# A selective scan in phases: two states over all 192 tokens instead of eight states over 64

**Profiler page.** One profiled execution on the slowest core, in us unless ns is written; L12 is line 12 of the kernel. 1 busy time (PEld: TensorE's weight loads), 2 busy tenths in 40 slices (PEclk: granted clock), 3 DMA queues, 4 the chain that ended last, 5 costly groups with the idle time before them and its releaser, 6 DMA issues.

```text
span 1387.4 us, 17266 instructions
## 1 busy us (share of the span) xinstructions
PE 1085.8 (78%) x6088; PEld 448.6 (32%) x6088; DVE 1101.9 (79%) x1374; ACT 827.4 (60%) x1537; POOL 834.2 (60%) x571
## 2 busy tenths in 40 slices
PE   2427777979888797979888797979888787879774
PEld 2202222333334332333334332333334332333233
DVE  5337878889887998789888999789988999787832
ACT  0148567647746577548755588548847586637401
POOL 0534595649645794649745694649745895556610
PEclk9658898989879998989979998989989997989875
DMA  6040010202030100202030111202030201102000
GB/s 194 12 126 1 31 62 19 74 1 92 1 101 0 61 33 31 71 1 91 2 101 1 47 46 34 69 0 92 1 101 1 76 17 61 40 26 67 0 9 9
DMA packets 27240, 62.50 MB, mean 45 GB/s; under 512 B 5650, under 2 KB 13907, under 8 KB 27027
## 3 DMA queue, kind: packets, MB, share of 16 engines
q1 hardware_dynamic: 25875, 59.82, 12.8%
q0 software_dynamic: 1280, 1.58, 0.8%
HBM read 58.64 MB, written 2.75 MB: 44 GB/s over the span
## 4 chain that ended last, share of the span: by engine, by line
PE 43%; DVE 22%; ACT 16%; issue 12%; POOL 5%; DMA 1%; SPq 0%; POOLq 0%; DVEq 0%; ACTq 0%
PE ps L667 13%; PE ps L654 11%; DVE slots L870 8%; ACT slots L466 6%; PE ps L566 5%; DVE diagB L820 4%; PE ps L603 3%; PE ps L571 2%; PE ps L624 2%; POOL slots L341 2%; PE ps L576 2%; POOL xc L218 1%; ACT L447 1%; DVE dtu L843 1%; ACT dtu L440 1%
## 5 line engine op out<-in xcount | busy, mean ns | idle before, releaser
L341 POOL TENSOR_TENSOR slots<-slots,crep 128x1024 f32<-128x1024 f32 x288 | 643.1, 2235 | 416.7 <-DVE carry L861 396.7
L870 DVE TENSOR_TENSOR_SCAN slots<-slots,ps 128x1024 f32<-128x1024 f32 x288 | 653.0, 2281 | 33.6 <-PE ps L654 19.3
L654 PE MATMUL ps<-diagB,dtuT 64*128 64x512 f32 x1152 | 379.0, 708 | 63.8 <-DVE slots L870 63.7
L466 ACT ACTIVATE slots<-dt,a_neg 128x378 f32<-128x378 f32 x768 | 401.3, 599 | 0.4
L667 PE MATMUL ps<-slots,ident 64*64 64x384 f32 x3072 | 320.7, 536 | 13.1 <-POOL slots L341 12.7
L667 PEld LDWEIGHTS ps<-slots,ident 64*64 64x64 f32 x3072 | 108.4, 143 | 249.8 <-issue 223.9
L654 PEld LDWEIGHTS ps<-diagB,dtuT 64*128 64x128 f32 x1152 | 106.5, 202 | 182.0 <-DVE slots L870 102.9
L461 ACT ACTIVATE slots<-zeros 128x49 f32<-128x49 f32 x96 | 27.3, 284 | 187.0 <-PE ps L667 186.9
L566 PE MATMUL ps<-x1T,w_in 96*128 96x384 f32 x192 | 89.8, 598 | 42.4 <-ACT gate L403 26.4
L861 DVE TENSOR_TENSOR carry<-a_first,slots 128x16 f32<-128x16 f32 x192 | 77.1, 402 | 42.1 <-PE ps L654 31.7
L218 POOL TENSOR_TENSOR xc<-xc,prods 128x384 f32<-128x384 f32 x84 | 79.2, 965 | 0.0
(11 more groups left out here) (122 smaller groups left out, 1165.5 us busy)
## 6 DMA issues: line engine op xcount, KB each, us to landing
crep<-c_rows SPq DMA_DIRECT2D x96, 512.0 KB, 3.7
slots<-in_x_pad SPq DMA_DIRECT2D x2, 1024.0 KB, 7.3
crep<-in_patches SPq DMA_DIRECT2D x1, 2048.0 KB, 10.0
out<-hh SPq DMA_DIRECT2D x16, 96.0 KB, 2.8
out<-hh SPq DMA_DIRECT2D x16, 48.0 KB, 3.0
w_in<-in_w_in SPq DMA_DIRECT2D x1, 576.0 KB
w_fc<-in_w_fc SPq DMA_DIRECT2D x2, 288.0 KB
c_rows<-xdbl SPq DMA_DIRECT2D x32, 12.0 KB
```

What stands on the lines that cost most here:

```text
L341: g.tensor_tensor(h, h, crep[:, PARTS * hf + j, :], ALU.mult).then_inc(S["prodd"], 1)
L466: ins = a(dst[:, :, n, 0:SPAN - 1], src, ACT.Exp, scale=a_neg[:, dr, c, hf * HS + n:hf * HS + n + 1])
L654: ins = mm(ps[:, Q % 2 * 2 + s, :], dtuT[rows, dr, p, c * 128:(c + 1) * 128], diagB[rows, dr, hf, p, :], start=True, stop=True, tile_posit ...
L870: v.tensor_tensor_scan(h, h, ps[:, b:b + 2, :].rearrange("p a b -> p (a b)")[:, way], 0.0, ALU.mult, ALU.add).then_inc(S["scanned"], 1)
```

**Starting point.**

- time, median of 3 runs: 1388.84 us (1388.18 to 1391.62)
- profiled execution: its own time: 1389.64 us
- profiled execution: span of the trace: 1387.4 us
- TensorE matmul (PE) busy: 1085.8 us (78%)
- TensorE weight load (PEld) busy: 448.6 us (32%)
- VectorE (DVE) busy: 1101.9 us (79%)
- ScalarE (ACT) busy: 827.4 us (60%)
- GpSimd (POOL) busy: 834.2 us (60%)
- chain that ended last: PE 43%, DVE 22%, ACT 16%, issue 12%, POOL 5%

**Reference program.**

```python
dA  = exp(einsum('bld,dn->bldn', dt, A))
dBu = einsum('bld,bln->bldn', dt * u, Bm)
def step(h, xs):
    dA_t, dBu_t, C_t = xs
    h = dA_t * h + dBu_t
    return h, einsum('bdn,bn->bd', h, C_t)
ys = scan(step, h0, ...)       # over the 192 tokens
y  = ys + u * Dskip
```

**Patch.** A phase now holds two states of both sequences over all 192 tokens: 768 columns, of which 384 lie at the end of one PSUM bank and 384 at the start of the next. A unit has 8 such phases and a block 48. The carries between parts, with their first decays (`first_args`, `first_exps`, `a_in`, `a_first`), are gone, and so are the zeros that ScalarE wrote into every slot; the zero columns between states are set once. Decays and states lie in two rings of six phases each, so the scan is no longer in place. A fill has 6 matmul calls of 128 columns (three parts, two sequences) where it had 2 of 512. `reduce` runs once in each phase, three phases behind the fill of the same phase. `xc`, `dt` and `y` are kept in token order; `xdbl` and `dtu` keep the order by parts. The tables that place `pre`, `post` and the other work are spread over 48 steps.

```diff
-HS = STATE // 2
-PHASE = PER * HS * SPAN
-UNITS, HALVES, PHASES = 6, 12, 36
-SLOTS = 3
+PAIRS = STATE // 2
+PHASE = PER * 2 * L
+UNITS, PHASES = 6, 6 * PAIRS
+DECAYS, HRING = 6, 6
+AHEAD, LAG = 4, 3
...
             def product(Q):
-                if j < PARTS - 1:
-                    at_least(pool, "carry_m", 2 * (Q // PARTS) + j + 1)
                 at_least(pool, "scanned", Q + 1)
-                h = seg(Q)
-                g.tensor_tensor(h, h, crep[:, PARTS * hf + j, :], ALU.mult).then_inc(S["prodd"], 1)
+                h = hring[:, Q % HRING, :]
+                g.tensor_tensor(h, h, crep[:, i, :], ALU.mult).then_inc(S["prodd"], 1)
...
-            def decays(G, n0, n1):
...
-                if n0 == 0:
-                    at_least(act, "reduced", G - SLOTS + 1)
-                    a(slot[:, 0:PARTS * PHASE + 1:SPAN], zeros[:, :], ACT.Identity)
...
+            def decays(Q):
+                at_least(act, "scanned", Q - DECAYS + 1)
+                at_least(act, "dt_ready", 2 * k + dr + 1)
...
+                for n in range(2):
+                    ins = a(dst[:, :, n, 0:L - 1], src, ACT.Exp, scale=a_neg[:, dr, c, 2 * i + n:2 * i + n + 1])
+                ins.then_inc(S["decay_ready"], 1)
...
             def fill(Q):
                 at_least(pe, "scanned", Q - 1)
...
-                for s in range(PER):
-                    rows = slice(s * SPAN, (s + 1) * SPAN)
-                    ins = mm(ps[:, Q % 2 * 2 + s, :], dtuT[rows, dr, p, c * 128:(c + 1) * 128],
-                             diagB[rows, dr, hf, p, :], start=True, stop=True, tile_position=(s * SPAN, 0))
+                for p in range(PARTS):
+                    for s in range(PER):
+                        rows = slice(s * SPAN, (s + 1) * SPAN)
+                        at = 0 if s else 512 - 2 * L
+                        bank = ps[:, Q % 2 * 2 + s, at:at + 2 * L].rearrange("p (n j t) -> p n j t", n=2, t=SPAN)
+                        ins = mm(bank[:, :, p, :], dtuT[rows, dr, p, c * 128:(c + 1) * 128],
+                                 diagB[rows, dr, p, 2 * i * SPAN:(2 * i + 2) * SPAN], start=True, stop=True,
+                                 tile_position=(s * SPAN, 0))
                 ins.then_inc(S["filled"], 1)
...
-            def reduce(G, part):
+            def reduce(Q):
...
+                if i == 0:
+                    at_least(pe, "y_taken", UNITS * k + u)
...
+                at_least(pe, "prodd", Q + 1)
+                v = hring[:, Q % HRING, :].rearrange("p (b n l) -> p n b l", b=PER, n=2)
+                four(ident, lambda odd: v[:, odd, :, :], dr == 1 and i == 0, i == PAIRS - 1)\
+                    .then_inc(S["reduced"], 1)
...
-                if Q >= 4 and (Q - 4) % PARTS < 2:
-                    reduce((Q - 4) // PARTS, (Q - 4) % PARTS)
+                if Q >= LAG:
+                    reduce(Q - LAG)
...
             def scan(Q):
-                    v.tensor_tensor(carry[:, :, :], af[:, :, hf * HS:(hf + 1) * HS], left, ALU.mult)\
-                        .then_inc(S["carry_m"], 1)
-                    dve.wait_ge(S["carry_m"], n)
...
-                    v.tensor_tensor(first, first, carry[:, :, :], ALU.add).then_inc(S["carry_a"], 1)
-                    dve.wait_ge(S["carry_a"], n)
...
+                at_least(dve, "decay_ready", Q + 1)
+                at_least(dve, "reduced", Q - HRING + 1)
...
+                filled = ps[:, Q % 2 * 2:Q % 2 * 2 + 2, :].rearrange("p a b -> p (a b)")[:, 512 - 2 * L:512 + 2 * L]
+                v.tensor_tensor_scan(hring[:, Q % HRING, :][:, way], decay[:, Q % DECAYS, dr:dr + PHASE][:, way],
+                                     filled[:, way], 0.0, ALU.mult, ALU.add).then_inc(S["scanned"], 1)
```

More of the change, by code:

```diff
@@ L52 @@
 CONVS = 6 * CH
-CONV_AT = {13: (0, 1), 14: (2, 3), 15: (4, 5), 17: (6, 7), 18: (8, 9), 19: (10, 11), 20: (12, 13), 21: (14, 15),
-           22: (16, 17)}
+CONV_AT = {17: (0, 1), 18: (2, 3), 19: (4, 5), 22: (6, 7), 23: (8, 9), 24: (10, 11), 26: (12, 13), 27: (14, 15),
+           28: (16, 17)}
 TAP_RING = 6
[L56 to L60, removed]
+SILU_AT = 30
+SOFT_B_AT, SOFT_F_AT = 6, 37
+SOFT_V = ({39: (0,), 40: (1, 2)}, {8: (0,), 9: (1, 2)})
+DTU_B_AT, DTU_F_AT = 10, 41
+LN_AT = (1, 2, 11)
 OUTP, NORM_T, FC1, FC2, FFF_T, LOGITS, COEF_T, FFF_OUT = (0, 1), (2, 3), (4, 5, 6), (7, 8), (9, 10), 11, 12, (13, 14)
 POST_USES = 15
[L64 to L67, removed]
+POST_PE = {8: 0, 9: 1, 16: 2, 17: 3, 19: 4, 20: 5, 21: 6, 25: 7, 26: 8, 32: 9, 33: 10, 34: 11, 39: 12, 41: 13, 42: 14}
+POST_TAKE = {9: 0, 10: 1, 17: 2, 18: 3, 20: 4, 21: 5, 22: 6, 26: 7, 27: 8, 33: 9, 34: 10, 35: 11, 40: 12, 42: 13, 43: 14}
+GELU_AT, WALK_AT = 23, 37
+NORM0_AT, NORM1_AT = (12, 13, 14), (28, 29, 30)
 def build(nc, A, out):
@@ L95, in build @@
         mhalf = sb("mhalf", [128, 2, TILES])
-        zeros = sb("zeros", [128, 49])
         h0 = sb("h0", [128, BLOCKS * TILES * DIM])
@@ L107, in build @@
         dtuT = sb("dtuT", [128, 2, PARTS, INNER])
[L108 to L113, removed]
+        diagB = sb("diagB", [128, 2, PARTS, STATE * SPAN])
+        decay = sb("decay", [128, DECAYS, PHASE + 1])
+        hring = sb("hring", [128, HRING, PHASE])
+        crep = sb("crep", [128, PAIRS, PHASE])
         yz = sb("yz", [128, CH, COLS])
@@ L121, in build @@
         gl = sb("gl", [128, CH, COLS])
-        one_e = [diagB[:, d, 1, :, :].rearrange("p j x -> p (j x)")[:, 0:CH * COLS] for d in range(2)]
+        one_e = [diagB[:, d, :, :].rearrange("p j x -> p (j x)")[:, 0:CH * COLS] for d in range(2)]
         st = sb("st", [128, TILES, 6])
@@ L146, in build @@
         boff = sb("boff", [128, NSEQ], I32)
-        sflat = slots[:, :, :].rearrange("p a b -> p (a b)")
-        shifted, plain, eq, run = (sflat[:, i * 2048:(i + 1) * 2048] for i in range(4))
+        eflat = decay[:, :, :].rearrange("p a b -> p (a b)")
+        hflat = hring[:, :, :].rearrange("p a b -> p (a b)")
+        shifted, plain = (eflat[:, i * 2048:(i + 1) * 2048] for i in range(2))
+        eq, run = (hflat[:, i * 2048:(i + 1) * 2048] for i in range(2))
         cflat = crep[:, :, :].rearrange("p a b -> p (a b)")
         patches = cflat[:, 0:FK * 1024].rearrange("p (k t) -> p k t", k=FK)
-        dflat = diagB[:, :, :, :, :].rearrange("p a b c x -> p (a b c x)")
+        dflat = diagB[:, :, :, :].rearrange("p a b x -> p (a b x)")
         w_tok = dflat[:, 0:FK * DIM].rearrange("p (k d) -> p k d", k=FK)
@@ L173, in build @@
             "gelu_done", "act_ready", "coef_ready", "tree_v", "out_sent",
-            *(f"c_loaded_{i}" for i in range(PIECES)))}
+            *(f"c_loaded_{i}" for i in range(PAIRS)))}
         def at_least(eng, name, value):
@@ L189, in where, with natural, by_part @@
             k, q = divmod(Q, PHASES)
[L190 to L198, removed]
+            u, i = divmod(q, PAIRS)
+            return k, u, u // CH, u % CH, i
+        def natural(x):
+            return x.rearrange("p (j b t) -> p b j t", b=PER, t=SPAN)
+        def by_part(x):
+            return x.rearrange("p (b j t) -> p b j t", b=PER, t=SPAN)
         def conv(eng, kk, i):
@@ L202, in conv @@
             n = CH * kk + c
-            dst = xc[:, dr, c, :].rearrange("p (j b t) -> p b j t", j=PARTS, b=PER)
+            dst = xc[:, dr, c, :].rearrange("p (b l) -> p b l", b=PER)
             def tap(s, off):
-                x = prods[:, (TAPS * n + s) % TAP_RING, off:off + PER * (L + MARGIN)].rearrange("p (b l) -> p b l", b=PER)
-                return x[:, :, 0:L].rearrange("p b (j t) -> p b j t", j=PARTS)
+                x = prods[:, (TAPS * n + s) % TAP_RING, off:off + PER * (L + MARGIN)]
+                return x.rearrange("p (b l) -> p b l", b=PER)[:, :, 0:L]
             moved = tap(s, MARGIN + (s if dr else -s))
@@ L256, in send_c @@
                 m = 2 * kk + dr
[L257 to L268, removed]
+                for odd in range(2):
+                    for b in range(PER):
+                        rows = xdbl[STATE + odd:2 * STATE:2, dr, :].rearrange("p (j b t) -> p b j t", b=PER, t=SPAN)
+                        sp.dma_start(bass.AP(cdram.tensor, m * PAIRS * PHASE + b * 2 * L + odd * L,
+                                             [[PHASE, PAIRS], [SPAN, PARTS], [1, SPAN]]), rows[:, b, :, :])\
+                            .then_inc(S["c_written"], 16)
+                sp.wait_ge(S["c_written"], 64 * (m + 1))
+                for i in range(PAIRS):
+                    at_least(sp, "prodd", 3 * PAIRS * (m - 1) + 2 * PAIRS + i + 1)
+                    sp.dma_start(crep[:, i, :], bass.AP(cdram.tensor, (m * PAIRS + i) * PHASE,
                                                         [[0, 128], [1, PHASE]])).then_inc(S[f"c_loaded_{i}"], 16)
@@ L315, in post_power @@
                     .then_inc(S[("hh_rs", "h1_rs")[which]], 1)
[L317 to L331, removed]
             def product(Q):
-                k, u, dr, c, hf, j, p = where(Q)
+                k, u, dr, c, i = where(Q)
                 if c == 0:
```

(154 more changed lines are left out.)

33 lines of the change are left out of this document (12 added, 21 removed).

**Estimate beforehand.** VectorE (133.9 us) and TensorE (132.4 us) shared the limit of a 156 us block; TensorE, at about 145 us, would bound a block of about 147. Eight times 9 us saved gave 72 us less: 1316 us, range 1245 to 1395.

**Effect.** The edit cost 5.4% of the run time.

The changed kernel takes 1463.6 us (1463.48 to 1465.4, 4 runs) against 1388.63 us before: a ratio of 1.0537 with a 95% interval of 1.0521 to 1.0553, 75 us slower. Its profiled execution has a span of 1461.8 us.

What follows compares the result with a forecast made beforehand.

Steps and rivals of the forecast that it cites:

- A scan of 768 columns takes 1745 ns: VectorE, steady block: 48 scans at 2.09 ns a column replace 36 of 2281 ns; a block's scans go from 82.1 to 83.8 us.
- VectorE saves the carries and needs 122 us a block: VectorE, steady block: 24 carries of 402 + 183 ns go, 14.0 us; busy time falls from 133.9 to about 122 us.
- GpSimd's wait on the carry is gone: Between VectorE and GpSimd: this wait goes together with the chain from scan to carry to bank to scan; no size given.
- A fill of 12 short matmuls takes 1.07 us: TensorE: 12 matmuls of 128 columns at 0.089 us each replace 4 of 512; a block's fills go from 38.2 to 51.3 us.
- The strongest way to a slower end: TensorE: short matmuls in alternating row halves overlap badly; fills 75 us a block, TensorE 169 us, time about 1,490 us.
- TensorE needs 145 us and becomes the bottleneck, VectorE no longer competes with it, and a block takes 147 us: Steady block: TensorE rises from 132.4 to about 145 us and alone limits; the block falls from 156 to about 147 us.
- the collision: Experiments' theory, not in the prediction: without the wait, GpSimd's product meets VectorE's SBUF operations; about 95 us of longer operations.
- The hand-over of the reduction banks: Reduction banks: only one fill lies between a unit's last reduction and the next unit's first; a risk without a size.

**Why the prediction was wrong.**

Forecast were 72 us less, and measured were 75 us more. The main cause of the slowdown is that the removed carry had also kept GpSimd's product out of the way of VectorE. The product used to wait for the carry, and so for all the work that VectorE does between two scans. Without it, product and work run into each other, and many of VectorE's operations that read SBUF alone stand still until GpSimd ends: VectorE's busy time stayed at 1102 us although 112 us of carries were gone. Holding the product back until that work is done, with nothing else altered but a memset of one column as the signal, took the changed kernel from 1463.6 to 1367.0 us, that is from 5.4% slower than the kernel before to 1.6% faster.

Point by point:

- *A scan of 768 columns takes 1745 ns.* Right: 1747 ns.
- *VectorE saves the carries and needs 122 us a block.* This is the step that failed. The carries went, but the other operations got longer by about as much: VectorE's busy time was 1101.9 us before and 1102.1 after, 133.4 us in a window of 166 us, which holds nearly one block. The sum took every other operation to keep its duration, whatever GpSimd did beside it. With the product held back VectorE's busy time is 1000.6 us, 123 to 124 us in a window of 156, which is what the sum had said.
- *GpSimd's wait on the carry is gone*, counted as a gain, without a price. It was the loss. GpSimd had waited 396.7 us for the carry in all, and these waits cost little: TensorE's reductions, which need the product, stood idle for it for 12.7 us in all. In the kernel before, too, leaving out the carries and this wait gave 1415 us, and leaving out the carries alone 1388, beside 1391 for the kernel before in the same runs.
- *A fill of 12 short matmuls takes 1.07 us*, from the price of short matmuls that reload each time. Too high: 0.87 us at the full granted clock, less than the 1.06 us of the fill of before, and 5 us a block more over the whole run, where 13 were forecast. The strongest way to a slower end that the prediction named, 0.13 us for each short matmul (a price for which it had no row), did not occur; with 0.87 us for 12, one cost 0.07 us. The time ended slower, for another reason.
- *TensorE needs 145 us and becomes the bottleneck, VectorE no longer competes with it, and a block takes 147 us.* Not so, and it did not come true without the collision either. With the product held back TensorE is busy for 135 to 138 us in a window of 156, VectorE for 123 to 124, and a block takes 153.4 us against 155.1 before: with time to spare on both, each still waits for the other (VectorE 210.6 us in all for the fill, where it had waited 51.0 us in the kernel before, and TensorE 85.9 us for the scan). Freed time on VectorE is worth little here: in the kernel before, leaving out the carries with the wait kept took 86 us off VectorE's busy time, as profiled in its longest execution, and 0.4% off the run. With almost no product in the way in either kernel, the changed one is 30.5 us faster (1321.8 against 1352.3, one run each); the prediction had 72.
- *The hand-over of the reduction banks* was named as a risk. TensorE's matmuls of the reduction stand idle for under 8 us in all in the changed kernel (6.8 us of it for the product); it cost next to nothing.

Why the same missing wait costs 97 us in the changed kernel and 28 us in the kernel before was not separated. Part of it is plain in the layout: before, one product of three never waited for a carry. The shorter scan is no plain reason: a product outlasts the scan beside which it could run by about as little in either kernel (medians of 1.82 against 1.75 us after, 2.35 against 2.29 us before). The kernel with the product held back stays 51 us above the forecast of 1316 us. Cutting the product to 16 columns takes 45 us more off it, but 36 us off the kernel before as well, so the product explains some 10 of these 51 us (one run each). VectorE's wait for the fill would fit the rest, as it stays at 201.6 us with hardly any product; what in the new phases makes that wait was not separated.

**What to carry to other kernels.**

Before a wait is taken away, look at what its engine will do earlier, and beside what: a wait of 397 us on an engine with time to spare had cost little, and a wait put in its place was worth 97 us of 1464. Where VectorE and GpSimd share the work, place GpSimd's long operations beside VectorE's operations that read PSUM, and let a semaphore keep them off the long ones that read SBUF alone; a memset of one column, 59 ns, is enough for the signal. When an engine's busy time does not fall though its work did, compare the mean durations of the same operation before and after, not only the counts.

**What the runs showed of the hardware.**

VectorE's float32 additions and multiplications of two SBUF tensors, and its normalisation of one, were shut out by GpSimd's additions and multiplications, and shut these out in turn, for whole instructions: an addition of 384 columns took up to 6.43 us in the changed kernel, through six operations of GpSimd that followed each other without a gap, and a product 2.84 us for 1.81. The statistics of the normalisation (`bn_stats`), which read SBUF too, stayed at 337 to 341 ns on average in the changed kernel, in the kernel before and with hardly any product in either. The scans, which read one operand from PSUM, stayed at 1747 ns in the changed kernel, at 1747 with the product held back and at 1748 with hardly any product.

Row-tiled matmuls of 64 rows by 128 columns cost less than other short ones had led to expect: 12 records with 12 weight loads in 0.87 us, 0.07 us each, where three records of 128 columns over all 128 rows (the transposes of `yz` in the kernel before, at 529.01 us) took 0.46 us to the start of the next group, 0.15 each. Both were at a granted clock of 1.00.
